# One decoder, one instruction order for each engine: the strings of turns are exchanged, and 252 unread products become 257

## The edit

All five strings of TURNS are exchanged. No step is added, dropped or changed, and every tile keeps its steps in the same order on each engine; what changes is how the tiles interleave, and where the fillers stand. At the same place in the string a different character stands, fillers left out, in 442 of 880 places on TensorE, 314 of 672 on VectorE, 287 of 688 on ScalarE, 53 of 152 on GpSimd and 20 of 96 on the DMA queue. TensorE has 257 fillers (152 m, 105 h) in place of 252 (120 m, 132 h). Counted along its string, this many fillers stand ahead of the last step of each tile:

| last step of tile | 0 | 1 | 2 | 3 | 4 | 5 | end |
|---|---|---|---|---|---|---|---|
| fillers, before | 142 | 151 | 162 | 172 | 182 | 207 | 252 |
| fillers, after | 122 | 134 | 154 | 170 | 183 | 207 | 257 |
| steps of all tiles, before | 206 | 319 | 429 | 537 | 643 | 839 | 880 |
| steps of all tiles, after | 204 | 315 | 424 | 539 | 643 | 834 | 880 |

Tiles 1 and 2 take their first step on TensorE as its 8th and 11th in place of its 19th and 33rd. TensorE's and the DMA queue's parts are whole; of the others only the first line is shown.

```diff
--- before.py
+++ after.py
@@ -117,42 +117,42 @@
 
 TURNS = {
     "pe": (
-        "0mmmmmmm000hh0h00hh0hhh0hhhhhhhhhhhhhhhh0hhh0hh00000hh0h0101101hh10hh0hhh011102hh0201hhhhhhhh11010h0hhhh"
-        "hhh01111hhhhhhhhhhhh0hhhhhh01001000000000100100122120220122010hhh0h10122020hhhhh0hh1210120122hhhhhhhhhhh"
-        "hhhhhhhhhhhhhhhhh1hhhhhh1221102010201010101102102121011001001200200200100100mmmm0001012012m2mmm10mm01002"
-        "1mmm100mm00100012000200022000120012012mm2212131213133231233213213122113311313311313113311321113123132322"
-        "121m1132mm2313121212131313m113m1mm1112131231233212123123mm3233324344434234443232442232422232422244424222"
-        "4432423244343mm34232m4223mm3424233223242424m224m2mm22232423432443232342434m34443545554354554535435334553"
-        "4335533553335533533534345354544343mmm3534mm4535344334353535m335m3mm33343534353455345345mm545554654665645"
-        "6665456644556446644666446446464464445464646564m54m6446565m44mm44564646545446454445mmm6546464644646mm6566"
-        "6576777676577766576777567757676777676567675m7656767576565557mm7575mm755mm55mm55mm557m557567756mm67576767"
-        "7765767657677677655666mm6766766m6677556m66767665576765577576556566555mmmmm665667676767566675767667567665"
-        "766775677mm77mm77mm77m77mm77m777mm7mm7mmmmmmmmmmmmmmmm7mm7m777hhhhhhh7hhhhh77777777777777777"
+        "0mmmmmmm000hh0hhh001hhhh102hhh20h00000hhhh000hh0hh01101hh0hh0hhh01110hhh0hh01h1hhhhhh1010101101h1hhhhhhh"
+        "1hh121hhhh02hh2022020012000001000100120021210hh0hhhhhhhhhh0210101h022201h0hhhh0hhhhhhhhhhh0hh01hhhhhh121"
+        "2121mm121mm0101010201020102101120101000200200101000mm0200001021021mmmmmmm10mm010201mmm100mm00100010002mm"
+        "0002000220012021212212312333231233312121223313311311311332113311211313111123123132mmmm2131211323211mm121"
+        "211313m1311mmm3mm11121112311323312mm23mm323232332434443424343423244244224442422442242242342242324232434m"
+        "m432mm2m2233mmmmmmmmm324234224322324322232224mm22242442432434m344435435554354555435343445535353535543355"
+        "3334353353343333544543534mm545353m3344mm4mmm33mmm5335m533mm35m3334333453434353554345345mm545554656665645"
+        "665654466466446646644664464464544644656454656mm654mm4m4455mmmmmm54645644654464544454445644464664646mm656"
+        "66756777657677766576677577777656777665767675m76567675755655657mmmmm7m755m7555m55mm55mm75557567756mm76767"
+        "676776576575576775677566mmm6657676665676667766755766676567557656765655mmmm665665666757676765766767576667"
+        "5667mmm677mm77mm77m77mm77mm77mm77m777mm7mm7mmmmmmmmmmmmmmmm7mm7m777hhhhhhh7hhhhh77777777777777777"
     ),
     "dve": (
-        "00000000000001000001000102110111210010011012010100000011011011100022222102001102220211001200211210111112"
...
+        "00121000000021000002000000001110110101010101110011010101000120012222221212100022211010001102210011011100"
...
     ),
     "act": (
-        "00000000000000001111100001121011202110001011100000000000011012202012201202212201210101202111112211212112"
...
+        "00000100012010202000001100011010110110101001122220211000022100010021002012200010111202000111122111212112"
...
     ),
     "pool": (
-        "00000010002111021101110000222210012221112011120333332322333122233144443443444233343254555554445535444536"
...
+        "01200000000121101111102200012200221021112101103323333222333122231434444444324433334253555554445545344553"
...
     ),
     "sp": (
-        "010000000002111111110013122222222221433333333325443444444436555555545476656666666777777777665577"
+        "010000000020011111111102132222222214333333233325444444344346555555554475666666666777777777665577"
     ),
 }
```

More of the change, by code:

```diff
@@ L131 @@
+        "676776576575576775677566mmm6657676665676667766755766676567557656765655mmmm665665666757676765766767576667"
+        "5667mmm677mm77mm77m77mm77mm77mm77m777mm7mm7mmmmmmmmmmmmmmmm7mm7m777hhhhhhh7hhhhh77777777777777777"
     ),
     "dve": (
-        "00000000000001000001000102110111210010011012010100000011011011100022222102001102220211001200211210111112"
-        "21210020000000000202000021221122120011001201201012211022202102200101110011031131111111131333333333223332"
-        "33333311321122123213312232331221333133313232123222222231221121422242444444444433344444424244432232334324"
@@ new lines @@
+        "21122220000000000000000202211122210011001201201011102202220120200110011121031131133111333311131333233322"
+        "33332333112211321233122132123321313333132321223133222212122221242242444444444444444444443322342244324432"
+        "43323243342344432442342442332232533533333555355533533353554554545555545544433453355434543355445335555535"
+        "43444445435544434434344364646666666666666666666655445666445466545564564556546664656465646444475575777777"
+        "55757557766777556775757677667655655756776677766777777775576666766566655666666656577777577756677667675676"
@@ L140 @@
+        "566777775776777777767576755656667777777777777777"
     ),
     "act": (
-        "00000000000000001111100001121011202110001011100000000000011012202012201202212201210101202111112211212112"
-        "00100100010020001001000100021022002010000101001000200202022032233233233231313211322111331131123111311111"
-        "12313233211132113112213213313111113113333143344344344342424422322232244222223342242224232344434224232242"
-        "23324324424222224224444254454555455453535533433345553343353335334333345354554335343353344354355353333335"
@@ L146 @@
-        "35555365655656666566445664545644466446444644444445464665654464564444646465464445455644646664766767776776"
-        "77776677767667667777677556655675757557555555555555775777577757775667766666766766756665676666565576577657"
-        "5665566566656666656656776777777757767777777777777777777777777777"
+        "00000100012010202000001100011010110110101001122220211000022100010021002012200010111202000111122111212112"
+        "10010010002001000100100200002102002010000101000100020020222032322333232333233221313311111312131112112111"
@@ new lines @@
+        "11133231331112311112212133131311111133333143433444434342424422244224224422222223222443424332433423222422"
+        "42432423223232222424444254454555455455545445533353543354333334333333334355553543533443343355535333333335"
+        "35555365565666566564646644546644664464444444444665466554655644544464645646454445445446466664767667776776"
+        "77767677767667667777677556556555767575755555555555757777577575775575676766576676667666667666566567655767"
+        "6657566566566665665666677777757777776777777777777777777777777777"
@@ L149 @@
     ),
     "pool": (
-        "00000010002111021101110000222210012221112011120333332322333122233144443443444233343254555554445535444536"
-        "566666566455665556477777766677676757767777656777"
+        "01200000000121101111102200012200221021112101103323333222333122231434444444324433334253555554445545344553"
+        "666666666545565565477777766676776775777767656777"
     ),
     "sp": (
-        "010000000002111111110013122222222221433333333325443444444436555555545476656666666777777777665577"
+        "010000000020011111111102132222222214333333233325444444344346555555554475666666666777777777665577"
```

## What the kernel has to compute

```python
x = _layernorm(x + _L0_attn_ref(x, ...))            # state-space scan (Mamba): in_proj, conv, silu, scan, gate, out_proj
x = _layernorm(x + _L0_xattn_ref(x, ctx_1024, ...)) # cross attention, one head, masked
x = _layernorm(x + _L0_ffn_ref(x, ...))             # expert choice: 8 experts, each takes its top 32 tokens, hidden 512, gelu
x = _layernorm(x + _L1_attn_ref(x, ...))            # linear attention, 16 heads, elu + 1
x = _layernorm(x + _L1_xattn_ref(x, ctx_1024, ...)) # cross attention, 16 heads of 8
x = _layernorm(x + _L1_ffn_ref(x, ...))             # mixture: 6 experts, top 2, hidden 256, exact gelu

def _L1_ffn_ref(x, Wg, bg, W1, b1, W2, b2):
    gate_logits = jnp.einsum('bsd,de->bse', x, Wg) + bg
    topk_w, topk_idx = jax.lax.top_k(gate_logits, TOP_K)
    topk_w = jax.nn.softmax(topk_w, axis=-1)
    combine = jnp.sum(jax.nn.one_hot(topk_idx, NUM_EXPERTS, dtype=x.dtype) * topk_w[..., None], axis=-2)
    h = jnp.einsum('bsd,edh->ebsh', x, W1) + b1[:, None, None, :]
    h = jax.nn.gelu(h, approximate=False)
    y = jnp.einsum('ebsh,ehd->ebsd', h, W2) + b2[:, None, None, :]
    return jnp.einsum('ebsd,bse->bsd', y, combine)
```

## The kernel as it stood

| what | value |
|---|---|
| time, median of 3 runs | 882.45 us (882.3 to 882.89) |
| profiled execution, its own time | 882.2 us |
| its span in the trace | 880.4 us |
| PE busy | 810.1 us, 92% |
| DVE, ACT, POOL busy | 603.3, 468.2, 286.7 us |
| mean granted TensorE clock | 0.995 of full |

### One profiled run, no edit

The page is one execution under the profiler, slowest core; times in us unless marked ns, Lnnn a source line. Parts: engine busy times, 40 slices in busy tenths (PEclk is TensorE's granted clock), DMA queues, the critical chain, the costliest instruction groups (busy, mean ns, idle before and its releaser), DMA issues.

```text
span 880.4 us, 20805 instructions
## 1 busy us (share of the span) xinstructions
PE 810.1 (92%) x8111; PEld 557.8 (63%) x8150; DVE 603.3 (69%) x1990; ACT 468.2 (53%) x863; POOL 286.7 (33%) x385
## 2 busy tenths in 40 slices
PE   5899999999999999999999999998999899899996
PEld 2457756866765657666775658666775567566645
DVE  4785598377677877587866777677679874557443
ACT  3463651654576534846366544865554545753732
POOL 2442452151416404452055402453416404310200
PEclk9999999999999999999999999999999999999998
DMA  8300022032102220024001320002301210320000
GB/s 313 123 1 14 24 66 57 16 73 65 45 4 74 44 66 3 2 76 118 1 16 44 67 73 1 16 13 73 96 15 50 68 44 4 74 72 1 27 1 13
DMA packets 23742, 42.89 MB, mean 49 GB/s; under 512 B 3150, under 2 KB 17116, under 8 KB 21852
## 3 DMA queue, kind: packets, MB, share of 16 engines
q1 hardware_dynamic: 23644, 41.55, 16.8%
HBM read 26.60 MB, written 14.68 MB: 47 GB/s over the span
## 4 chain that ended last, share of the span: by engine, by line
PE 35%; DVE 10%; ACT 7%; issue 2%; POOL 1%; POOLq 0%; DVEq 0%; ACTq 0%
PE bank L907 6%; PE bank L922 6%; PE bank L695 3%; PE bank L714 3%; PE bank L496 2%; PE bank L491 2%; PE bank L634 2%; ACT HF L1581 1%; PE bank_heads L850 1%; ACT L1581 1%; DVE st L961 1%; PE bank L679 1%; PE bank L566 1%; DVE R L1388 1%; POOL sm L1623 1%
## 5 line engine op out<-in xcount | busy, mean ns | idle before, releaser
L1623 POOL TENSOR_TENSOR sm<-sm,neg_half 128x4 f32<-128x4 f32 x56 | 59.2, 1058 | 368.0 <-DVE sm L975 355.8
L1581 ACT ACTIVATE HF<-bank,w_columns 128x512 f32<-128x512 f32 x90 | 61.3, 686 | 89.6 <-PE bank L907 89.4
L907 PE MATMUL bank<-T,w_we 128*128 128x512 f32 x180 | 97.2, 624 | 9.5 <-ACT HF L1581 9.5
L922 PEld LDWEIGHTS bank<-w_we,HF 128*128 128x128 f32 x720 | 85.5, 192 | 13.2 <-issue 12.0
L922 PE MATMUL bank<-w_we,HF 128*128 128x128 f32 x720 | 88.8, 277 | 0.4 <-DVE R L1388 0.4
L1665 POOL TENSOR_SCALAR PT<-w_shapes,sm 128x128 f32<-128x128 f32 x128 | 51.5, 426 | 90.0 <-DVE sm L1095 76.6
L1686 POOL TENSOR_SCALAR HF<-w_shapes,sm 128x128 f32<-128x128 f32 x64 | 50.0, 799 | 83.9 <-DVE sm L1224 83.9
L954 DVE TENSOR_REDUCE sm<-bank 128x4 f32<-128x512 f32 (+1 forms) x104 | 65.4, 644 | 14.6 <-PE bank_heads L810 3.9
L1388 DVE SCALAR_TENSOR_TENSOR R<-bank,sm,R 128x128 f32<-128x128 f32 x180 | 50.4, 340 | 33.6 <-PE bank L922 33.6
L695 PE MATMUL bank<-A,w_w 128*128 128x128 f32 x480 | 67.9, 284 | 5.5 <-ACT HF L1516 4.9
L695 PEld LDWEIGHTS bank<-A,w_w 128*128 128x128 f32 x480 | 58.7, 191 | 16.0 <-ACT HF L1516 9.6
(11 more groups left out here) (242 smaller groups left out, 1843.9 us busy)
## 6 DMA issues: line engine op xcount, KB each, us to landing
KS<-k_parts SPq DMA_DIRECT2D x16, 384.0 KB
w_w<-in_w_w SPq DMA_DIRECT2D x2, 2048.0 KB, 11.6
k_parts<-PT SPq DMA_DIRECT2D x16, 256.0 KB, 2.4
q_parts<-HT SPq DMA_DIRECT2D x8, 384.0 KB, 2.6
QS<-q_parts SPq DMA_DIRECT2D x16, 192.0 KB
A<-in_x SPq DMA_DIRECT2D x8, 256.0 KB, 3.6
CT<-in_ctxT SPq DMA_DIRECT2D x8, 256.0 KB
A<-in_ctx SPq DMA_DIRECT2D x8, 256.0 KB, 2.9
```

Source lines behind the costliest of these rows:

```text
L907: mm(bank[g][up_bank(i, g, n)][:], wt["we1"][:, e, f * P:(f + 1) * P], flat(T[g]), start=True, stop=True).then_inc(counted["e_up"][g], 1)
L922: last = mm(bank[g][down_bank(i, g, e)][:, b * P:(b + 1) * P], HF[e % 2][g][:, f, b * P:(b + 1) * P], wt["we2"][:, e, f, :], start=(f == 0 ...
L1581: act.activation(HFW[g][:, 2 * (e % 2) + f, :], bank[g][up_bank(i, g, n)][:], ACT.Gelu, bias=col["b1"][:, n:n + 1]).then_inc(counted["e_ac ...
L1623: pool.tensor_tensor(sm[6][g][:, first:first + GB], sm[7][g][:, 0:GB], neg_half[:], ALU.pow)\
```

## On the chip

The edit cost 0.75% of the run time.

The new order took 889.31 us (median of 4 runs, 888.4 to 889.77); the old one, run beside it, 882.41 us. The ratio is 1.0075, with a 95% interval of 1.006 to 1.009. The forecast was 878.5 us.

What follows compares the result with a forecast made beforehand. The prediction took TensorE, 92% busy, to bound the kernel. Its sum was 882.5 us, less 7.6 for fewer fillers in the opening, plus 3.5 for later fillers, giving 878.4 us; it predicted 878.5 us, range 870 to 887.

Steps and rivals of the forecast that it cites:

- the new order costs TensorE no new waits: Whole kernel: real products stay the same; the sum has no term for new waits from the changed order.
- TensorE bounds the kernel, so the time moves by fillers, idle time and clock: Whole span: TensorE 92% busy, longest single wait after the start at most 0.7 us; real products unchanged.
- A filler takes 379 ns: Price of each filler on TensorE: 252 make 95.5 us, 257 make 97.4 us.
- The opening gains 7.6 us: Up to tile 0's last step: 20 fewer fillers, real products of tiles 1 and 2 replace them, 7.6 us gained.
- way to the other side: Front fillers' waits return as idle time, later fillers delay real products: 887 us; chance of slower by over 0.2%: 0.27.
- Some 60% of the later fillers fall into waits, 3.5 us are paid: After tile 0: 25 more fillers, 9.5 us; about 60% fall into waits, leaving 3.5 us to pay.
- The clock may give something back: Two late stages at clock 0.96 and 0.95, worth at most about 4 us; more late fillers may win some, none counted.

## Review

### Why the prediction was wrong

The forecast was 878.5 us, 4 us faster; the kernel became 6.9 us slower, 889.31 us, outside the range of 870 to 887.

The main cause: the new order brings four GpSimd operations of tile 3 (three that split the key into parts, and a memset of 1.81 us) and the memset of tile 6 to the same moment as work on VectorE that TensorE's next product needs, above all the normalised rows. VectorE stands still meanwhile: a row operation with a median of 0.34 us took 3.05 us, and TensorE, which takes its steps in a fixed order, waited 4.3 us at 400 us and 1.8 us at 693 us, each time followed by 3.4 us at half clock. With only those GpSimd operations held back by a wait, and every string as in the new order, the kernel took 881.06 us: 8.2 us less, which is the whole loss of 6.9 us and 1.3 us more. With only the two memsets held back it took 884.42 us. Up to 1.7 us of each of these gains may be a stretch at half clock at 118.8 us, ahead of everything that was edited, which was there in the new order's trace and not in theirs.

- **The step that failed: the new order costs TensorE no new waits.** The prediction counted fillers and gave the exchange of some 45% of the places in the strings no cost of its own; it named idle time as a way for the time to move, and put no figure to it behind the opening. It did not ask whether operations of two engines that slow each other would now meet. Measured, such meetings cost up to 8.2 us. The old profile showed the effect: its longest row operation took 2.09 us, with a median of 0.34.
- **TensorE bounds the kernel, so the time moves by fillers, idle time and clock.** This held: TensorE was busy 1.1 us and idle 5.0 us more. The reading behind it was too kind: the old order's longest single wait after the start is not 0.7 us but 1.8 us, on another line, and half clock followed it.
- **A filler takes 379 ns.** Mis-sized. 379 ns is the duration of one record. In a row nine fillers took 2.11 us, and one starts every 0.216 us. The 20 fewer fillers of the opening are 4.3 us, not 7.6, and the 25 more behind it 5.4, not 9.5.
- **The opening gains 7.6 us.** This step failed too. Tiles 1 and 2 start earlier, but tile 0's last product starts at 232.7 us in place of 233.5, and tile 1's at 333.9 in place of 336.0. The fillers had stood for waits, and a part of these came back as idle time: over the first 132 us it grew from 16.6 to 19.1 us, with one wait of 2.0 us at 115 us, for tile 0's linear attention, and half clock after it. The prediction had this as its way to the other side; that half of it was right.
- **Some 60% of the later fillers fall into waits, 3.5 us are paid.** No run shows such a payment: without the 85 fillers in the middle the kernel took 892.8 us, 3.5 us longer. The other half of the way to the other side, the later fillers delaying real products, found no support; its 887 us came near by another cause.
- **The clock may give something back.** It took more: three stretches at half clock ahead of the tail where the old order has one, at most 3.4 us. The Trainium skill, page "TensorE: Matmul & The Clock Gate", section "HAM oscillation — how this bites in real kernels", describes waits that drop the clock again and again; the trace agrees, with 10.2 us at 0.50 that began in a wait of 6.2 us when the fillers were out.

What stays open: how much each of the two meetings costs, since the clock fell at different places from one kernel to the next; whether the old order would gain as much if its own meeting were taken out; and whether the opening by itself is neutral. A kernel with the new opening and the old rest took 887.6 us, but the joint added 3.5 us of waits of its own.

### What to carry to other kernels

When only the order changes, the sum of the work says little: look for operations of VectorE and GpSimd that may meet, and for places where TensorE's order has nothing but fillers ahead of a product that waits for VectorE. Look for them by the maximum of a group's durations, not by its mean; 3052 ns beside a median of 342 shows it in one line. A long operation costs only where it is waited for: the old order's of 2.09 us did little harm. Here the meetings were taken out by waits on the engine that has time, GpSimd, without touching the order.

Products that nobody reads and that stand in waits can be worth more than they cost: with 85 of them left out this kernel took 3.5 us longer. Take their price from a row of them (0.216 us each here), not from one record.

### What the hardware showed that was not expected

- A VectorE operation stood still through two GpSimd operations in a row (a TENSOR_TENSOR of 1.15 us and a memset of 1.81 us), although its record starts before both of theirs and the first ended meanwhile. With the memset held back, it ended with the TENSOR_TENSOR: 1.31 us in place of 3.05.
- A wait of 2.0 us at 115 to 117 us was followed by half clock in the traces of two kernels (the new order, and the one with two VectorE steps moved) and not in those of four others in which TensorE has the same steps and the same wait up to there. Of two runs of one kernel the time differed by up to 4.8 us (879.25 and 884.02). After a wait of this length the clock may or may not fall.
